# Batch moved to the columns of the probability-value product, one normalising instruction, and a new order of the token loop

## What was changed

In the probability-value product each sequence of the tile now has its own columns, and the rows hold all four slots of head pairs: 16 matmuls of 64 columns stand where 8 of 128 stood. After the transpose back a row is a token of either sequence, and one instruction over 128 rows writes `att` where four over 64 rows did. The layer norms of both residuals (`x1`, `x2`) go from `tensor_scalar` with two per-row scalars to `scalar_tensor_tensor` with the second one broadcast. All stages are written out in a new order on each of the four engines, the pipeline has a step less (SKEW 12), several stages move by a step, many buffers go from rings of two to rings of four, and the stages and the expert stage get other PSUM banks. The numbers and shapes of the other instructions stay.

```diff
-SKEW = 13
+SKEW = 12
-RESIDUAL_LAG = 0
-CONTEXT_LAG = 0
+RESIDUAL_LAG = 1
+CONTEXT_LAG = 1
...
-        bA, bE, bC, bD = ps7, ps5, ps2, ps3
-        hid = [ps6, ps4, ps1, ps0]
+        bA, bE, bC, bD = ps0, ps4, ps2, ps5
+        hid = [ps1, ps6, ps7, ps3]
...
-                    after(pe, S.pTc1, u)
+                    after_last(pe, (S.x1p, u - 1), (S.attTc, u - 1), (S.attn, u - 1), (S.oc, u - 1), (S.x1p, u - 2), (S.attTc, u - 2))
+                    after(pe, S.pTc0, u)
                     for half, pt in enumerate([pT0[s % 2], pT1[s % 2]]):
-                        for z in range(4):
-                            m = mm(ps6[SLOT * z:SLOT * (z + 1), half * 128:half * 128 + 128], vb[s % 4][:, SLOT * z:SLOT * (z + 1)],
-                                   pt[:].rearrange("p (r g b q) -> p g b r q", r=R // 2, g=2, b=2)[:, z % 2, z // 2], start=True, stop=True)
+                        for bb in range(2):
+                            for r2 in range(2):
+                                for gp in range(2):
+                                    z = 2 * r2 + gp
+                                    m = mm(ps6[SLOT * z:SLOT * (z + 1), (2 * half + bb) * SEQ:(2 * half + bb + 1) * SEQ],
+                                           vb[s % 4][:, SLOT * (2 * bb + gp):SLOT * (2 * bb + gp + 1)],
+                                           pt[:].rearrange("p (r g b q) -> p r g b q", r=R // 2, g=2, b=2)[:, r2, gp, bb], start=True, stop=True)
                     m.then_inc(S.pv, 1)
...
-                    V.tensor_scalar(x2[s % 8][:, 0:E], x2p[s % 2][:], mv2[s % 4][:, 0:1], rstd2[s % 4][:, 0:1], ALU.subtract, ALU.mult).then_inc(S.x2, 1)
+                    V.scalar_tensor_tensor(out=x2[s % 8][:, 0:E], in0=x2p[s % 4][:], scalar=mv2[s % 4][:, 0:1], in1=rstd2[s % 4][:].broadcast_to([P, E]), op0=ALU.subtract, op1=ALU.mult).then_inc(S.x2, 1)
...
-                    oT = ps6[:, 0:2 * P].rearrange("q (r m s) -> q r m s", r=R // 2, m=2 * G)
-                    rd = rden[s % 4][:].rearrange("q (r m) -> q r m", r=R // 2)
-                    for bb in range(2):
-                        for r2 in range(2):
-                            rows = slice(SEQ * r2, SEQ * (r2 + 1))
-                            m = tt(att[s % 2][SEQ * bb:SEQ * (bb + 1), :].rearrange("q (m r z d) -> q z r m d", m=G, r=R // 2, z=2)[:, r2],
-                                   oT[rows, :, G * bb:G * (bb + 1), 0:DH],
-                                   rd[rows, :, G * bb:G * (bb + 1)].unsqueeze(3).broadcast_to([SEQ, R // 2, G, DH]), ALU.mult)
-                    m.then_inc(S.attn, 1)
+                    tt(att[s % 4][:].rearrange("q (m y d) -> q y m d", m=G, d=DH),
+                       ps6[:, 0:2 * P].rearrange("q (y m s) -> q y m s", m=G, s=16)[:, :, :, 0:DH],
+                       rden[s % 4][:].rearrange("q (y m) -> q y m", m=G).unsqueeze(3).broadcast_to([P, G, G, DH]), ALU.mult).then_inc(S.attn, 1)
...
-                    V.tensor_scalar(x1[s % 2][:], x1p[s % 2][:], mv1[s % 4][:, 0:1], rstd1[s % 4][:, 0:1], ALU.subtract, ALU.mult).then_inc(S.x1, 1)
+                    V.scalar_tensor_tensor(out=x1[s % 4][:], in0=x1p[s % 4][:], scalar=mv1[s % 4][:, 0:1], in1=rstd1[s % 4][:].broadcast_to([P, E]), op0=ALU.subtract, op1=ALU.mult).then_inc(S.x1, 1)
```

More of the change, by code:

```diff
@@ L200, in build @@
         drow16, dmask16 = sb("drow16", [P, P], BF16), sb("dmask16", [P, P], BF16)
-        xT, vb, cT = (ring(n, 4, [P, P]) for n in ("xT", "vb", "cT"))
-        x_in, xb, V = (ring(n, 4, [P, E]) for n in ("x_in", "xb", "V"))
+        xT, vb, cT, x1T, prodT, Z = (ring(n, 4, [P, P]) for n in ("xT", "vb", "cT", "x1T", "prodT", "Z"))
+        U, cxT, x2T = (ring(n, 4, [P, P]) for n in ("U", "cxT", "x2T"))
+        x_in, xb, att, attT, x1p, x1 = (ring(n, 4, [P, E]) for n in ("x_in", "xb", "att", "attT", "x1p", "x1"))
+        x1b, V, cs, x2p = (ring(n, 4, [P, E]) for n in ("x1b", "V", "cs", "x2p"))
         rc, rs = (ring(n, 2, [P, QKW]) for n in ("rc", "rs"))
@@ L218, in build @@
         ve1, rstd1, nm, den, ve2, rstd2 = (ring(n, 4, [P, 1]) for n in ("ve1", "rstd1", "nm", "den", "ve2", "rstd2"))
[L219 to L220 removed]
         QK, PT = (ring(n, 2, [P, 2 * P]) for n in ("QK", "PT"))
[L222 removed]
+        s5, d5, e5 = (ring(n, 4, [P, 5 * H]) for n in ("s5", "d5", "e5"))
         w5 = ring("w5", 2, [P, 9 * H])
+        pd = ring("pd", 2, [P, P])
         rdn = ring("rdn", 2, [P, 1])
@@ L413, in step @@
[L413 to L423, removed]
@@ L456, in step @@
                     after(pe, S.U, u)
[L457 to L466, removed]
@@ new lines, in step @@
+                u, s = t - 4, k - 4
+                if live(u):
+                    after_last(pe, (S.qTc, u + 3), (S.vc, u), (S.x1Tc, u - 1), (S.qTc, u + 2), (S.vc, u - 1), (S.x1Tc, u - 2))
+                    after(pe, S.x1, u)
+                    tr(ps7[:, 0:P], x1[s % 4][:], K.ident).then_inc(S.x1T, 1)
+                u, s = t - 3, k - 3
+                if live(u):
+                    after(pe, S.attn, u)
+                    tr(ps6[:, 0:P], att[s % 4][:], K.ident).then_inc(S.attT, 1)
@@ new lines, in step @@
+                u, s = t - 1, k - 1
+                if live(u):
+                    after(pe, S.qTc, u)
+                    after(pe, S.kfm, u)
+                    mm(ps0[:, 0:256], qT_s[s % 2][:, 256:384], kfm[s % 2][:], start=True, stop=True)
+                    mm(ps0[:, 256:512], qT_s[s % 2][:, 384:512], kfm[s % 2][:], start=True, stop=True).then_inc(S.s1, 1)
+                u, s = t - 2, k - 2
+                if live(u):
+                    after_last(pe, (S.pTc1, u), (S.LG, u - 6), (S.pTc0, u - 1), (S.pTc1, u - 1), (S.LG, u - 7), (S.pTc0, u - 2))
+                    for q in range(4):
+                        m = tr(ps2[:, q * P:(q + 1) * P], pr0[s % 2][:, q * P:(q + 1) * P], K.ident)
+                    m.then_inc(S.pT0, 1)
@@ new lines, in step @@
+                u, s = t - 4, k - 4
+                if live(u):
+                    after(pe, S.x1Tc, u)
+                    mm(ps3[:, 0:P], W.Wq, x1T[s % 4][:], start=True, stop=True).then_inc(S.q2, 1)
+                u, s = t - 3, k - 3
+                if live(u):
+                    after(pe, S.attTc, u)
+                    mm(ps6[:, 0:E], attT[s % 4][:], W.Wout, start=True, stop=True).then_inc(S.wout, 1)
+                u, s = t - 3, k - 3
+                if live(u):
+                    after_dma(pe, c_loaded[s % 4], turn(i, s, 4))
+                    mm(ps7[:, 0:P], W.Wk, cT[s % 4][:], start=True, stop=True)
+                    mm(ps7[:, P:2 * P], cT[s % 4][:], W.Wv, start=True, stop=True).then_inc(S.kv, 1)
@@ new lines, in step @@
+                u, s = t - 6, k - 6
+                if live(u):
+                    after_last(pe, (S.pd, u + 1), (S.kf, u + 5), (S.x2p, u - 1), (S.pd, u), (S.kf, u + 4), (S.x2p, u - 2))
+                    after(pe, S.cxc, u)
+                    mm(ps4[:, 0:E], cxT[s % 4][:], W.Wo, start=True, stop=True).then_inc(S.wo, 1)
+                u, s = t - 7, k - 7
+                if live(u):
+                    after(pe, S.base, i * 2 + (s - 1) // 4 - 1)
+                    after(pe, S.x2, u)
+                    tr(ps5[:, 0:P], x2[s % 8][:, 0:E], K.ident).then_inc(S.x2T, 1)
@@ new lines, in step @@
+                u, s = t - 1, k - 1
+                if live(u):
+                    after_last(pe, (S.vb, u + 1), (S.sub0, u - 1), (S.vb, u), (S.sub0, u - 2))
+                    mm(ps1[:, 0:256], qT_s[s % 2][:, 0:128], kfm[s % 2][:], start=True, stop=True)
+                    mm(ps1[:, 256:512], qT_s[s % 2][:, 128:256], kfm[s % 2][:], start=True, stop=True).then_inc(S.s0, 1)
+                u, s = t - 5, k - 5
+                if live(u):
+                    after_last(pe, (S.q2c, u + 1), (S.cxc, u - 1), (S.U, u - 1), (S.PTc, u - 1), (S.q2c, u), (S.cxc, u - 2))
+                    after(pe, S.w5, u)
+                    tr(ps3[:, 0:P], w5[s % 2][:, H:H + P], K.ident)
+                    tr(ps3[:, P:2 * P], pd[s % 2][:], K.ident).then_inc(S.PT, 1)
@@ new lines, in step @@
+                u, s = t - 2, k - 2
+                if live(u):
+                    after_last(pe, (S.x1p, u - 1), (S.attTc, u - 1), (S.attn, u - 1), (S.oc, u - 1), (S.x1p, u - 2), (S.attTc, u - 2))
+                    after(pe, S.pTc0, u)
+                    for half, pt in enumerate([pT0[s % 2], pT1[s % 2]]):
+                        for bb in range(2):
[5 more added lines that the diff above has]
+                                           pt[:].rearrange("p (r g b q) -> p r g b q", r=R // 2, g=2, b=2)[:, r2, gp, bb], start=True, stop=True)
+                    m.then_inc(S.pv, 1)
@@ new lines, in step @@
+                    mm(ps4[:, 0:P], drow16[:], dmask16[:], start=True, stop=False)
+                    mm(ps4[:, 0:P], Z[s % 4][:], QK[s % 2][:, 0:P], start=False, stop=True).then_inc(S.sd, 1)
+                u, s = t - 8, k - 8
+                if live(u) and s % 4 == 3:
```

(187 more changed lines are left out.)

327 lines of the change are left out of this document (74 added, 253 removed).

## What the kernel has to compute

```python
q = _rope(q)
k = _rope(k)
k = jnp.repeat(k, g, axis=2)
v = jnp.repeat(v, g, axis=2)
scores = jnp.einsum('bqhd,bkhd->bhqk', q, k) * scale
scores = jnp.where(causal[None, None], -jnp.inf, scores)
w = jax.nn.softmax(scores, axis=-1)
out = jnp.einsum('bhqk,bkhd->bqhd', w, v).reshape(b, s, E)
return out @ Wout + bout
...
x = _layernorm(x + _L0_attn_ref(...), axis=-1)
```

## Baseline

| | before |
|---|---|
| time, median of 3 | 770.18 us |
| the profiled execution's own time | 768.77 us |
| its span in the trace | 767.0 us |
| TensorE busy (matmuls) | 694.7 us, 91% |
| VectorE busy | 616.2 us, 80% |
| ScalarE busy | 531.7 us, 69% |
| GpSimd busy | 467.9 us, 61% |
| mean granted TensorE clock | 0.965 |

### Profiler output for the unedited kernel

One profiled execution on the slowest core, in us unless ns is written; L12 is line 12 of the kernel. 1 busy time (PEld: TensorE's weight loads), 2 busy tenths in 40 slices (PEclk: granted clock), 3 DMA queues, 4 the chain that ended last, 5 costly groups with the idle time before them and its releaser, 6 DMA issues. The chain is left out here.

```text
span 767.0 us, 18800 instructions
## 1 busy us (share of the span) xinstructions
PE 694.7 (91%) x5092; PEld 541.6 (71%) x5092; DVE 616.2 (80%) x2624; ACT 531.7 (69%) x1870; POOL 467.9 (61%) x821
## 2 busy tenths in 40 slices
PE   2899999999999999999999999999851999999980
PEld 1789888888888888888888888888740444444430
DVE  1589999999999999999999999999951365556550
ACT  0699889888988988988898998989620433333220
POOL 1355557667676766767766676666563266656663
PEclk9999999999999999999999999999965999999995
DMA  5011001111110101011011011101006343434200
GB/s 185 19 33 29 25 22 37 32 33 30 39 31 28 36 29 31 29 37 31 28 38 31 28 31 34 31 28 53 12 22 193 115 142 116 145 107 146 80 32 13
DMA packets 41226, 41.42 MB, mean 54 GB/s; under 512 B 7181, under 2 KB 32820, under 8 KB 41056
## 3 DMA queue, kind: packets, MB, share of 16 engines
q1 hardware_dynamic: 36704, 32.40, 14.1%
q0 software_dynamic: 4480, 8.53, 3.3%
HBM read 30.49 MB, written 11.20 MB: 54 GB/s over the span
## 5 line engine op out<-in xcount | busy, mean ns | idle before, releaser
L676 ACT ACTIVATE gl<-ps,wr 128x512 f32<-128x512 f32 x76 | 52.1, 687 | 93.1 <-PE ps L539 92.2
L1056 POOL DMA_INDIRECT out<-on,ids x76 | 75.1, 988 | 56.2 <-issue 52.6
L1036 POOL DMA_INDIRECT routed_rows<-x,ipos x64 | 67.7, 1057 | 55.9 <-POOL x L1033 54.0
L539 PE MATMUL ps<-xrT,wr 128*128 128x512 f32 x152 | 74.1, 612 | 0.9 <-DVE xrT L950 0.9
L543 PE MATMUL ps<-gl,wr 128*128 128x512 f32 x152 | 68.4, 592 | 0.0
L987 POOL TENSOR_TENSOR qkp<-rc,rs 64x160 f32<-64x160 f32 x64 | 33.1, 517 | 55.3 <-DVE rs L740 55.3
L594 ACT ACTIVATE pr<-ps,nmx 128x64 f32<-128x64 f32 x256 | 62.8, 370 | 0.0
L584 ACT ACTIVATE pr<-ps,nmx 128x64 f32<-128x64 f32 x256 | 60.1, 327 | 1.0 <-DVE nmx L784 0.4
L875 DVE TENSOR_TENSOR att<-ps,rden 64x64 f32<-64x64 f32 x256 | 56.3, 220 | 2.7
L1003 POOL TENSOR_TENSOR rstd<-ve,cst 128x1 f32<-128x1 f32 x64 | 36.2, 566 | 35.9 <-DVE ve L776 35.9
L1022 POOL TENSOR_TENSOR kfm<-kf,cst 128x256 f32<-128x256 f32 x64 | 39.3, 615 | 28.0 <-DVE kf L817 28.0
(11 more groups left out here) (172 smaller groups left out, 2427.7 us busy)
## 6 DMA issues: line engine op xcount, KB each, us to landing
wr<-wpack SPq DMA_DIRECT2D x19, 514.5 KB
xr<-routed_rows SPq DMA_DIRECT2D x19, 264.0 KB, 2.8
xT<-xT_in SPq DMA_DIRECT2D x64, 64.0 KB, 1.9
x_in<-x SPq DMA_DIRECT2D x64, 64.0 KB, 1.9
cT<-cT_in SPq DMA_DIRECT2D x64, 64.0 KB, 1.8
routed_rows<-padrows SPq DMA_DIRECT2D x7, 264.0 KB, 2.5
out<-on,ids POOLq DMA_INDIRECT x76
cst<-consts SPq DMA_DIRECT2D x1, 1129.0 KB, 5.2
```

Of the source, the lines that this page charges most:

```text
L539: mm(hid[fc][:], hw_[:, fc * P:(fc + 1) * P], xrT[(k - 1) % 2][:], start=True, stop=True).then_inc(S.h_ps, 1)
L676: nc.scalar.activation(gl[(k - 1) % 2][:, fc, :], hid[fc][:], ACT.Gelu, bias=wr[(k - 1) % 4][:, FF + FC * E + fc:FF + FC * E + fc + 1]).th ...
L1036: Q.indirect_dma_start(xs, bass.IndirectOffsetOnAxis(ipos[s // 4 % 2][:, (s % 4):(s % 4) + 1], 0), x2[s % 8][:], None, bounds_check=DUMMY ...
L1056: Q.indirect_dma_start(out, bass.IndirectOffsetOnAxis(ids[(k - 2) % 4][:, q:q + 1], 0), on[(k - 2) % 4][:, q, :], None, bounds_check=TOKEN ...
```

## A guess before measuring

The prediction took VectorE to bound the steady token loop. 64 tiles x 0.5 us gives 32 us, plus a few from a shorter drain: 770 less 34 is 736 us, 8 in 10 between 718 and 754 us.

## Measured

| | before | after |
|---|---|---|
| time, median of 4 | 769.79 us (767.92 to 771.06) | 731.28 us (731.07 to 731.57) |
| span of the profiled execution | 767.0 us | 729.2 us |
| VectorE busy | 616.2 us, 80% | 576.5 us, 79% |
| TensorE busy | 694.7 us, 91% | 664.9 us, 91% |
| ScalarE busy | 531.7 us, 69% | 522.4 us, 72% |

What follows compares the result with a forecast made beforehand.

Steps and rivals of the forecast that it cites:

- That VectorE and not TensorE was the limit: Steady token loop: VectorE, busy 194.55 of 200 us, bounds the kernel; TensorE's 197.97 us is no proof of a limit.
- the strongest way to slower: TensorE already the real limit; doubled weight loads add 0.38 us per tile, to 794 us; slower by over 0.5%: 0.07.
- The normalisation's 0.56 us: VectorE, per tile: four normalising instructions, 880 ns in all, become one of about 319 ns, giving back 560 ns.
- The second residual's 0.30 us: VectorE, per tile: its normalisation falls from 621 ns to near 319 ns in three-operand form, giving back 300 ns.
- TensorE's price of 0.1 to 0.4 us for twice the weight loads: Probability-value product: 0.76 us of loads covers 0.65 us of matmuls, so TensorE pays 0.1 to 0.4 us per tile.
- VectorE's load of 7.35 us: Token loop: VectorE's work per tile falls from about 8.2 us to some 7.35 us.
- the period of 7.9 us: Token loop: the new order leaves a period per tile near 7.9 us, against 8.43 us between two xT loads.
- joint limits: Token loop after the change: TensorE and ScalarE bound it together, ScalarE keeping its 7.5 us per tile.
- The few us from one step less at the end of the pipeline: Pipeline drain: one step less gives a few us beyond the loop's 32 us.

## Review

### Why the prediction was right, and which of its terms were off

The kernel got faster from 769.79 to 731.28 us, ratio 0.9497 (0.948 to 0.9515); 736 us with 718 to 754 us had been predicted.

**Main cause, shown.** VectorE set the period of the token loop, and the new product shortened its work. In the old order, with only the new product and the single normalising instruction (and the loop moved in the code, see below), the kernel took 737.9 us, ratio 0.9595: about four fifths of the gain. With the new order alone and the old product it took 776.0 us, slower than before. The normalisation held VectorE for 0.95 us per tile before (from the start of its four instructions to the start of the next) and for 0.20 us as one instruction. The period followed, but not by the whole of it: 8.35 us before, 7.80 us with the product change in the old order, 7.76 us after.

**That VectorE and not TensorE was the limit: right.** The prediction named TensorE's 99% as the strongest way to slower. TensorE's loads waited 0.7 us per tile before; with the new product alone, in the old order and with the loop moved in the code, these waits were gone. A busy share of 99% had hidden a queue that waited for VectorE.

**The normalisation's 0.56 us: mis-sized, 0.75 us measured.** It was reckoned from mean durations, 4 x 220 ns less 319 ns. A duration is not what an instruction costs the engine: the single one lasts 280 ns, but the next starts 0.20 us after it. And four of 220 ns held the engine for 0.95 us in the old form, which changes the half of the partitions from one instruction to the next, but for 0.75 us when they were split so that pairs stay in one half. In the old form each started 220 to 240 ns behind the one ahead, after it had ended; in a pair that stays in one half the second started about 130 to 150 ns behind the first. With the new product and four such instructions in the old order the kernel took 757.0 us: 12 us of the gain come from the layout alone, before any instruction was saved, and 64 x 0.20 us is 13 us. The Trainium skill, VectorE: DVE Perf Modes, section "Two Vector instructions with no wait between them", says that an instruction whose operands start in another group of 32 partitions than those ahead of it is held until all earlier ones have finished; the trace agrees, with 0.93 us against 0.72 us for four instructions of the same size.

**The second residual's 0.30 us: this step failed.** The three-operand form was to bring 621 ns near 319 ns. It measured 544 ns, and with TENSOR_SCALAR put back alone in both residuals the kernel took 731.68 us, the same. The form was not what made it slow. After, the same instruction took 0.63 us in one tile and 0.34 us in the next; the timeline of the slow one, with GpSimd's instructions beside it, and of the quick one, with the one ahead of it:

```profile
299.67 0.51 POOL L985 TENSOR_TENSOR qkp<-rc,rs 64x160 f32<-64x160 f32 x1 [0.27 <-DVE rs L725]
299.70 0.63 DVE L742 SCALAR_TENSOR_TENSOR x<-x2p,mv,rstd 128x128 f32<-128x128 f32 x1
...
300.32 0.52 POOL L994 TENSOR_TENSOR qkp<-rc,rs 64x160 f32<-64x160 f32 x1
```

```profile
307.44 0.52 POOL L985 TENSOR_TENSOR qkp<-rc,rs 64x160 f32<-64x160 f32 x1 [0.25 <-DVE rs L725]
307.48 0.52 DVE L737 TENSOR_TENSOR gr<-ge,cst 128x16 f32<-128x16 f32 x1
307.92 0.34 DVE L742 SCALAR_TENSOR_TENSOR x<-x2p,mv,rstd 128x128 f32<-128x128 f32 x1
```

The VectorE instruction that starts just behind GpSimd's `qkp` ends only after it: in the second tile that is `gr`, 16 columns in 0.52 us, and `x2` behind it is quick. From 120 to 480 us all 35 normalisations of `x2` beside `qkp` took 0.55 to 0.64 us, and the 12 behind `gr` 0.34 us; with TENSOR_SCALAR put back they took 0.48 to 0.57 us and 0.33 to 0.34 us in the same places. In the kernel before, all 43 in that stretch stood beside GpSimd's `kfm` and took 0.60 to 0.63 us:

```profile
299.80 0.61 POOL L1022 TENSOR_TENSOR kfm<-kf,cst 128x256 f32<-128x256 f32 x1 [0.35 <-DVE kf L817]
...
299.89 0.60 DVE L840 TENSOR_SCALAR x<-x2p,mv,rstd 128x128 f32<-128x128 f32 x1
```

So some 0.3 us was there to be had, from the place beside GpSimd and not from the form; one tile in four got it, through the new order. The Trainium skill, SBUF — State Buffer, section "Who interferes with whom", says that a VectorE instruction with two SBUF inputs, or TENSOR_SCALAR in its fast mode, takes turns with GpSimd's reads, and the later one waits for the whole of the other; the trace agrees, 0.34 us free against 0.63 us beside `qkp`. No run was made that moves the pair apart, so this cause is read from the timelines and not shown by an experiment.

**TensorE's price of 0.1 to 0.4 us for twice the weight loads: not there.** Twice the loads were to take 0.76 us, longer than the matmuls beside them. The product took 0.65 us before and after, and its loads went from 0.38 to 0.49 us.

**VectorE's load of 7.35 us and the period of 7.9 us.** Measured were a load of 7.50 us (193.31 of 200 us at a period of 7.76 us) and a period of 7.76 us. The two mis-sized savings (0.19 us too little, 0.22 us too much) nearly cancel, which is luck. Even so the sum does not close: the load before was 8.12 us (350.08 of 360 us at 8.35 us, where 8.2 us had been reckoned from a single pair of loads 8.43 us apart), and less 0.75 and 0.08 us it would be 7.29 us, so that some 0.2 us came back in other instructions of VectorE, which no run takes apart. That TensorE's price did not come fits a time 5 us under the forecast. That TensorE and ScalarE would be joint limits is in line with the shares after (TensorE 200.00, ScalarE 188.34 of 200 us); VectorE, with 193.31 us, was nearly as full as before (194.46 us); nothing was run to tell the three apart.

**The few us from one step less at the end of the pipeline: 1.2 us.** From the last load of `xT` to the end of the span it is 257.8 us before and 256.6 us after. Of the 37.8 us of the whole span 28 us lie in the 47 periods between the first and the last load that the loop issues, and 8.6 us ahead of them, in the filling of the pipeline (first load at 116.7 and at 108.1 us).

**The new order.** It was trusted only to leave a period near 7.9 us. On top of the new product it is worth some 7 us (737.9 to 731.3 us), mostly in filling the pipeline (the loop's first load stands at 108.1 us in place of 113.7 us); with the old product it costs 6.6 us (776.0 against 769.4 us). Which of order, lags, rings and banks does this, no run shows.

### What to carry to other kernels

Cost a small VectorE instruction by the time from its start to the start of the next, not by its duration, and lay data out so that consecutive instructions stay in the same partitions; one instruction over 128 rows for four over 64 gave back 0.75 us where the sum of durations promised 0.6 us, though the period of the whole loop fell by 0.59 us only. A TensorE busy share near 100% beside a VectorE at 97% says little: look for waits of its weight loads (32.0 us of 360 us here), and for whether they go when VectorE's work is cut. When one part of a change is tested alone, look for stalls at the loop's turn before its time is believed.

### What the runs showed of the hardware that was not expected

With the new product alone VectorE stood still for 2.35 to 2.74 us at each turn of its loop, 12.9 us in all, while 30 packets of instructions were loaded from 120 to 480 us where the kernel before loads 7. With 24 memsets of an unused tile at the head of its program, ahead of a wait, which move its loop to another place in the code, there were 7 packets and no stall, and the kernel took 737.9 us in place of 747.3 us. The Trainium skill, Runtime: NRT & Kernel Launch, section "Instruction fetch mechanics", says that a taken branch to a target outside the two blocks of code held by the engine waits for a load; the trace agrees, with the added packets and up to 2.74 us per turn.
